# Loading the first chunks' operands and building the gate's first-layer rows in the FIR stage, with shared SBUF space and a store of the inverses in two parts

## What was changed

The tiles `w1b`, `wst`, `tinv` and a flat tile `win` now live across both stages. The FIR's window tile is a view of `win`; in the fused stage `win` holds the chunk operands (`qT`, `kT`, `kv`), the branches and `do`, and the space of `tinv` holds `hid`, `hm`, `bT5`, `h2`, `x2` and `h2T`. In the first stage SyncE loads the operands of the first two groups after the FIR's stores have landed. ScalarE's queue loads the gate's rows, TensorE builds the sums ahead of FIR group 8, and VectorE adds and copies them ahead of inverse column 8. The inverses are stored by eight DMAs, four for the first two groups' chunks and four for the rest, on two semaphores that the fused stage waits for where it needs them. VectorE's `constants()` runs ahead of chunk 4 and without the gate's rows; TensorE's is gone, with two waits ahead of step 6.

```diff
+def chunk_operands(K):
+    win = K.win[:, :]
+    n = NSLOT * 2 * H * GC * CH
+    return (carve(win, 0, (NSLOT, 2, H, GC * CH)), carve(win, n, (NSLOT, 2, H, GC * CH)),
+            carve(win, 2 * n, (NSLOT, 2, GC, C)))
+
+def load_chunk_operands(K, engine, g, landing):
+    qT, kT, kv = chunk_operands(K)
+    s = g % NSLOT
+    for b in range(B):
+        tok = slice(b * L + g * GC * CH, b * L + (g + 1) * GC * CH)
+        for n, x in enumerate((qT, kT)):
+            src = K.qk_d[n].rearrange("k (x d) t -> d (k x) t", d=D)[:, :, tok]
+            engine.dma_start(x[b // 2 * D:(b // 2 + 1) * D, s, b % 2, :, :], src).then_inc(landing.sem, 16)
+        for n in range(2):
+            engine.dma_start(kv[b * CH:(b + 1) * CH, s, n, :, :],
+                             K.qkv_d[1 + n, tok, :].rearrange("(c i) f -> i c f", i=CH)).then_inc(landing.sem, 16)
...
 def long_fir_and_inverses(K):
...
-        vwin = K.sb(st, "vwin", [P, B, WPB, C])
+        vwin = carve(K.win[:, :], 0, (B, WPB, C))
...
         def on_sp():
...
             out(1)
-            sp.wait_ge(s_to.sem, s_to.at(0))
             sp.wait_ge(s_fo.sem, s_fo.at(0))
+            for g in range(NSLOT):
+                load_chunk_operands(K, sp, g, s_pre)
+            sp.wait_ge(s_pre.sem, s_pre.at(0))
...
         def on_act():
...
                 act.dma_start(K.rqt[r, :, :], K.qn_d[b * L:(b + 1) * L, :].rearrange("(c i) h -> i c h", i=CH)).then_inc(s_q.sem, 16)
+            act.dma_start(w1m[0:D, 0, :], a["gW1"][C:C + D, :]).then_inc(s_w1.sem, 16)
+            for n in range(NBR):
+                r = C + 3 * D * n
+                if n:
+                    act.dma_start(w1m[(n % 2) * D:(n % 2 + 1) * D, n // 2, :], a["gW1"][r:r + D, :]).then_inc(s_w1.sem, 16)
+                for s in range(2):
+                    act.dma_start(w1s[:, n, s, :], a["gW1"][r + (s + 1) * D:r + (s + 2) * D, :]).then_inc(s_w1.sem, 16)
+            act.dma_start(K.w1b[:, :, :], a["gW1"][C + 3 * NBR * D:, :].rearrange("(k p) n -> p k n", p=P)).then_inc(s_w1.sem, 16)
             act.wait_ge(s_b.sem, s_b.at(0))
             act.activation(bs[:, :, :], bs[:, :, :], ACT.Sigmoid).then_inc(s_sg.sem, 1)
...
         def on_dve():
...
             for j in range(CH - 1):
                 nc_, ni = j + 1, CH - 1 - j
+                if j == CH // 4:
+                    dve.wait_ge(s_m.sem, s_m.at(0))
+                    dve.tensor_tensor(K.w1b[:, :, :], K.w1b[:, :, :], p1m[:, :, :], ALU.add).then_inc(s_ma.sem, 1)
+                    dve.tensor_copy(K.wst[:, :, :], p1s[:, :, :]).then_inc(s_ma.sem, 1)
...
         def on_pe():
+            def first_layer():
+                pe.wait_ge(s_half.sem, s_half.at(0))
+                pe.wait_ge(s_w1.sem, s_w1.at(0))
+                for k in range(2):
+                    pe.matmul(p1m[:, k, :], half[:, :], w1m[:, k, :], start=True, stop=True)
+                for h in range(H):
+                    for n in range(NBR):
+                        for s in range(2):
+                            c = 2 * NG - 1 - (s * NG + (n // 2) * 2 * H + h * 2 + n % 2)
+                            i = pe.matmul(p1s[:, h, :], pick[:, c:c + P], w1s[:, n, s, :], start=(n + s == 0),
+                                          stop=(n == NBR - 1 and s == 1))
+                i.then_inc(s_m.sem, 1)
+
             for g in range(NG8):
+                if g == 2 * NB:
+                    first_layer()
...
         def on_pool():
...
             pool.wait_ge(s_f.sem, s_f.at(0))
-            pool.dma_start(K.tinv_d.rearrange("u j h i -> (u j h i)").rearrange("(p x) -> p x", p=P), flat).then_inc(s_to.sem, 16)
+            units = K.tinv_d.rearrange("u j h i -> (u j h i)").rearrange("(p x) -> p x", p=P)
+            for landing, first, last in ((K.s_t0, 0, NSLOT * GC // 2), (K.s_t1, NSLOT * GC // 2, P // B)):
+                for b in range(B):
+                    r = slice(b * P // B + first, b * P // B + last)
+                    pool.dma_start(units[r, :], flat[r, :]).then_inc(landing.sem, 16)
...
 def delta_gate_mix(K):
...
             def chunks_in(g):
...
+                if g == NS:
+                    sp.wait_ge(K.s_t1.sem, K.s_t1.at(0))
                 for b in range(B):
                     units = K.tinv_d[b * T + g * GC:b * T + (g + 1) * GC].rearrange("c j h i -> j c (h i)")
-                    sp.dma_start(mp[block(b), s, :, :, :].rearrange("p c h i -> p c (h i)"), units).then_inc(s_in[s].sem, 16)
-                    for n, x in enumerate((qT, kT)):
-                        src = K.qk_d[n].rearrange("k (x d) t -> d (k x) t", d=D)[:, :, b * L + g * GC * CH:b * L + (g + 1) * GC * CH]
-                        sp.dma_start(x[half_of(b // 2), s, b % 2, :, :], src).then_inc(s_in[s].sem, 16)
-                    for n in range(2):
-                        tok = K.qkv_d[1 + n, b * L + g * GC * CH:b * L + (g + 1) * GC * CH, :]
-                        sp.dma_start(kv[block(b), s, n, :, :], tok.rearrange("(c i) f -> i c f", i=CH)).then_inc(s_in[s].sem, 16)
+                    sp.dma_start(mp[block(b), s, :, :, :].rearrange("p c h i -> p c (h i)"), units).then_inc(s_mp[s].sem, 16)
+                if g >= NS:
+                    load_chunk_operands(K, sp, g, s_in[s])
...
+            sp.wait_ge(K.s_t0.sem, K.s_t0.at(0))
             for g in range(NS):
                 chunks_in(g)
-            sp.dma_start(w1m[0:D, 0, :], a["gW1"][C:C + D, :]).then_inc(s_w.sem, 16)
...
...
         # VectorE
             def constants():
...
-                dve.wait_ge(s_m.sem, s_m.at(0, 1))
-                dve.tensor_tensor(w1b[:, :, :], w1b[:, :, :], pX[:, 0:2, :], ALU.add).then_inc(s_ma.sem, 1)
-                for h in range(H):
-                    dve.wait_ge(s_m.sem, s_m.at(0, h + 2))
-                    dve.tensor_copy(wst[:, h, :], pS).then_inc(s_ma.sem, 1)
+                dve.wait_ge(K.s_t1.sem, K.s_t1.at(0))
...
-                if s == 2:
+                if s == GC:
                     constants()
...
         # TensorE
-            def constants():
-                ...
-                for h in range(H):
-                    if h:
-                        pe.wait_ge(s_ma.sem, s_ma.at(0, h + 1))
-                    for n in range(NBR):
-                        for s in range(2):
-                            c = 2 * NG - 1 - (s * NG + (n // 2) * 2 * H + h * 2 + n % 2)
-                            i = pe.matmul(pS, pick[:, c:c + P], w1s[:, n, s, :], start=(n + s == 0), stop=(n == NBR - 1 and s == 1))
-                    i.then_inc(s_m.sem, 1)
-                pe.wait_ge(s_ma.sem, s_ma.at(0))
-                pe.wait_ge(s_tw0.sem, s_tw0.at(0))
...
-                if s == 2:
-                    constants()
+                if s == BEHIND:
+                    pe.wait_ge(s_w.sem, s_w.at(0))
+                    pe.wait_ge(s_tw0.sem, s_tw0.at(0))
```

More of the change, by code:

```diff
@@ L1 @@
+import math
 from contextlib import ExitStack
@@ L29 @@
 R = B * NE
+NG = H * NBR
+GC, NSLOT = 4, 2
+NEW = P - CH
+WPB = -(-L // NEW)
 EPS_LN, EPS_L2, EPS_RMS = 1e-5, 1e-6, 1e-5
@@ L132, in row, with carve @@
         return self.rows[:, n, t // TPB, :]
+def carve(flat, at, shape):
+    n = math.prod(shape)
+    names = [f"d{i}" for i in range(len(shape))]
+    return flat[:, at:at + n].rearrange(f"p ({' '.join(names)}) -> p {' '.join(names)}", **dict(zip(names, shape)))
+def chunk_operands(K):
[14 more added lines that the diff above has]
+                             K.qkv_d[1 + n, tok, :].rearrange("(c i) f -> i c f", i=CH)).then_inc(landing.sem, 16)
 def modulation(K):
@@ L626, in long_fir_and_inverses @@
 def long_fir_and_inverses(K):
-    pe, dve, act, pool, sp = K.pe, K.dve, K.act, K.pool, K.sp
+    pe, dve, act, pool, sp, a = K.pe, K.dve, K.act, K.pool, K.sp, K.a
     with ExitStack() as st:
@@ L631, in long_fir_and_inverses @@
         NG8, NQ = C // G, P // CH
-        NEW = P - CH
-        WPB = -(-L // NEW)
         COLS = NEW + STRIP
@@ L636, in long_fir_and_inverses @@
         NS = UNITS * H // P
-        vwin = K.sb(st, "vwin", [P, B, WPB, C])
+        vwin = carve(K.win[:, :], 0, (B, WPB, C))
         band = K.sb(st, "band", [P, NB, G, COLS])
         amat = K.sb(st, "amat", [P, NS, CH, CH])
-        tinv = K.sb(st, "tinv", [P, 2, CH, H, CH])
+        tinv = K.tinv
+        w1m = K.sb(st, "w1m", [P, 2, P])
+        w1s = K.sb(st, "w1s", [D, NBR, 2, P])
+        half = K.sb(st, "half", [P, P])
+        pick = K.sb(st, "pick", [D, P + 2 * NG - 1])
         prod = K.sb(st, "prod", [P, NS * CH * CH // 4])
@@ L647, in long_fir_and_inverses @@
         pn = K.ps(st, "pn", [P, 2, H, CH])
+        p1m = K.ps(st, "p1m", [P, 2, P])
+        p1s = K.ps(st, "p1s", [P, H, P])
         flat = tinv[:, :, :, :, :].rearrange("p u j h i -> p (u j h i)")
@@ L655, in long_fir_and_inverses @@
         s_q, s_qe, s_qs, s_nr = p.dma(1, B), p.sig(), p.sig(), p.sig(1, 2)
-        s_tn, s_f, s_fo, s_to = p.sig(), p.sig(1, 2 * (CH - 1)), p.dma(1, 4 * B), p.pool_dma()
```

(65 more changed lines are left out.)

## The program it belongs to

```python
def _delta_rule(q, k, v, beta, chunk=32):
    ...
    A = -jnp.tril(jnp.einsum('bhncd,bhned->bhnce', kb, k), -1)
    T = solve_triangular(eye - A, jnp.broadcast_to(eye, A.shape), lower=True)
    u = T @ v
    w = T @ kb
    def step(S, inp):
        qi, ki, ui, wi = inp
        attn = jnp.tril(qi @ ki.transpose(0, 1, 3, 2))
        u_i = ui - wi @ S
        o_i = qi @ S + attn @ u_i
        return (S + ki.transpose(0, 1, 3, 2) @ u_i, o_i)
    ...

def _gate(hidden, branches, W1, b1, W2, b2, temp, eps_floor):
    def stats(p):            # mean, root mean square, maximum, each broadcast over the 64 of p
        ...
    head_in = jnp.concatenate([hb] + [stats(p) for p in branches] + list(branches), -1)
    hmid = jax.nn.gelu(head_in @ W1 + b1, approximate=False)
    ...

branches = [_fir(v, fir_s), _fir(v, fir_l), delta_o, v]
w = _gate(x, branches, gW1, gb1, gW2, gb2, temp, eps_floor)
o = sum((w[..., i:i + 1] * branches[i] for i in range(4)))
```

## Baseline

| | |
|---|---|
| time, median of 3 runs | 2104.33 us (2098.6 to 2108.16) |
| profiled execution: time, span | 2108.59 us, 2106.8 us |
| PE busy, share of the span | 1393.7 us, 66% |
| VectorE (DVE) busy | 1504.7 us, 71% |
| ScalarE (ACT) busy | 1022.1 us, 49% |
| GpSimd (POOL) busy | 540.9 us, 26% |
| granted TensorE clock, mean | 0.795 |

### Profiler output for the unedited kernel

One profiled execution on the slowest core, in us unless ns is written; L12 is line 12 of the kernel. 1 busy time (PEld: TensorE's weight loads), 2 busy tenths in 40 slices (PEclk: granted clock), 3 DMA queues, 4 the chain that ended last, 5 costly groups with the idle time before them and its releaser, 6 DMA issues. The chain is left out here.

```text
span 2106.8 us, 45772 instructions
## 1 busy us (share of the span) xinstructions
PE 1393.7 (66%) x17482; PEld 996.8 (47%) x17482; DVE 1504.7 (71%) x3073; ACT 1022.1 (49%) x1945; POOL 540.9 (26%) x438
## 2 busy tenths in 40 slices
PE   3777888883266068999999999999887200462600
PEld 2444555552266057666777666766665200241400
DVE  2788888883599425677777777877775699994046
ACT  0566666672122012567777777877785000342500
POOL 0244444444000000011211111111221000563756
PEclk8899898996578556989999999999996555676855
DMA  7244444436976636655555665563421060231355
GB/s 123 77 151 151 151 151 150 148 124 130 202 165 157 182 60 154 148 135 149 146 145 144 151 145 150 147 154 93 109 66 53 15 199 0 68 90 48 101 152 186
DMA packets 469430, 267.08 MB, mean 127 GB/s; under 512 B 248096, under 2 KB 452000, under 8 KB 468704
## 3 DMA queue, kind: packets, MB, share of 16 engines
q1 hardware_dynamic: 433248, 226.88, 40.8%
q0 software_dynamic: 8416, 21.28, 3.5%
q10 hardware_dynamic: 27552, 16.00, 3.3%
HBM read 151.34 MB, written 112.72 MB: 125 GB/s over the span
## 5 line engine op out<-in xcount | busy, mean ns | idle before, releaser
L1058 POOL TENSOR_TENSOR pr<-br,wk 128x1024 f32<-128x1024 f32 x64 | 135.8, 2121 | 764.2 <-DVE two L1309 598.8
L448 DVE SCALAR_TENSOR_TENSOR acc<-proj,cw,acc 128x512 f32<-128x512 f32 x288 | 271.1, 942 | 59.9 <-ACT acc L412 51.9
L515 PE MATMUL pP<-hT,wqkv 128*128 128x512 f32 x384 | 215.8, 691 | 66.0 <-ACT acc L412 51.5
L1758 ACT ACTIVATE hgT<-pT,scT 128x128 f32<-128x128 f32 x128 | 51.6, 453 | 263.0 <-PE pT L1740 262.9
L802 PE MATMUL pf<-vwin,band 128*96 128x88 f32 x512 | 79.3, 333 | 94.3 <-DMA band<-taps_d 94.3
L515 PEld LDWEIGHTS pP<-hT,wqkv 128*128 128x128 f32 x384 | 73.7, 213 | 132.0 <-ACT acc L412 57.1
L1158 DVE SCALAR_TENSOR_TENSOR xx<-pU,nrk,kv 128x128 f32<-128x128 f32 x256 | 77.4, 344 | 79.8 <-PE pU L1366 75.0
L1475 PE MATMUL pM<-bT,w1b 128*128 128x512 f32 x256 | 132.1, 642 | 0.0
L802 PEld LDWEIGHTS pf<-vwin,band 128*96 128x96 f32 x512 | 78.4, 198 | 95.1 <-DMA vwin<-qkv_d 50.8
L1366 PEld LDWEIGHTS pU<-state,kq 64*64 64x64 f32 x2048 | 85.8, 149 | 51.9 <-issue 47.7
L1093 ACT ACTIVATE bT<-pX 128x512 f32<-128x512 f32 x128 | 76.4, 597 | 67.8 <-PE pX L1433 67.6
(11 more groups left out here) (226 smaller groups left out, 3789.5 us busy)
## 6 DMA issues: line engine op xcount, KB each, us to landing
qkv_d<-tm SPq DMA_DIRECT2D x48, 512.0 KB, 3.0
qk_d<-sil SPq DMA_DIRECT2D x32, 512.0 KB, 3.9
kv<-qkv_d SPq DMA_DIRECT2D x128, 128.0 KB, 3.3
br<-qkv_d SPq DMA_DIRECT2D x128, 128.0 KB, 3.0
xw<-in_x SPq DMA_DIRECT2D x16, 512.0 KB, 4.8
hT_d<-hT SPq DMA_DIRECT2D x16, 512.0 KB, 3.7
band<-taps_d SPq DMA_DIRECT2D x128, 64.0 KB, 2.1
qT<-qk_d SPq DMA_DIRECT2D x64, 128.0 KB, 3.2
```

Of the source, the lines that this page charges most:

```text
L448: dve.scalar_tensor_tensor(acc[:, m % 2, :], proj[:, m, at:at + WIN], cw[:, m, tap:tap + 1], acc[:, m % 2, :], ALU.mult, ALU.add).then_inc ...
L515: i = pe.matmul(pP[:, m % 2, :], wqkv[:, k, m // 2, (m % 2) * P:(m % 2 + 1) * P], hT[:, t % 2, k, :], start=(k == 0), stop=(k == KT - 1))
L1058: pool.tensor_tensor(pr[:, :, :, :, :].rearrange("p k h n d -> p (k h n) d"), groups(t), wk[:, t // GT % 2, t % GT, :, :, :].rearrange("p ...
```

## Measured

Run time went up by 0.81%.

The change made the kernel slightly slower, by 0.8%: less than 2%, but the interval of the ratio doesn't reach 1. It takes 2120.24 us (median, 2114.84 to 2128.06) against 2103.87 us (2093.07 to 2114.92) for the kernel before beside it: ratio 1.0081, 95% interval 1.0061 to 1.0100. The forecast was 2074 us with a range of 2062 to 2089.

What follows compares the result with a forecast made beforehand. It took the span between the inverses and the fused stage's first tiles as a chain of waits, no engine full. Sum: -29.9 + 3.5 - 3.4 = -29.8 us, carried to the end, giving 2074 us, range 2062 to 2089.

Steps and rivals of the forecast that it cites:

- the stretch from the last inverse step to the first chunk: Between inverses and fused stage: only the small first store, four loads and their landing remain, 15 us instead of 27.4.
- The forecast's rival: Ahead of the fused stage: 13 loads delay inverses 25 us, first loads wait 8 us more; about 2101 us, same (chance 0.06).
- The loads ahead of the sigmoid: ScalarE's queue, first stage: 13 added loads at about 0.6 us of issue each start the inverses 8 us later.
- The small matmuls: TensorE, FIR stage: the 32 matmuls for the gate's rows fit into its idle 31 us before its ninth group.
- the 1.1 us of adding and copying: VectorE, between inverse steps: adding and copying the gate's rows puts another 1.1 us there.
- The block of constants: Fused stage after two chunks, PE and VectorE standing still: 29.9 us removed, 3.5 us of VectorE's other constants stay behind chunk 3.

## Review

### Why the prediction was wrong

**The main cause.** The change forecast as 30 us faster was 0.8% slower (2120.24 against 2103.87 us) because the 4 MB store of the inverses, cut into parts of 4 and 28 neighbouring partitions, took about 40 us from its first issue instead of 11.6, and no engine passed the barrier before it had ended. From the last inverse step to the barrier's end the trace has 41.5 us instead of 12.4. With one store of all 128 partitions in place of the eight, and the rest of the change kept, the stretch was 12.4 us again and the kernel took 2088.57 us, 0.9877 of the kernel before (0.9811 to 0.9944).

**The step that failed.** The forecast took the store's 11.6 us as a matter of bytes: it gave the stretch from the last inverse step to the first chunk 15 us (27.5 before), since only the small first part and four loads had to land. The trace has 45.0 us, 30 more than forecast. The forecast had GpSimd's eight issues in mind (4.3 us), which are harmless: eight stores that each take all 128 partitions and an eighth of the columns needed 13.8 us to the barrier. It didn't ask which partitions a part covers. Four stores of 32 neighbouring rows needed 22.8 us, with the DMA engines 88% busy and each 32 KB row taking 2.5 us of an engine instead of 1.22. The eight uneven parts needed 41.5 us with the engines 53% busy. So of the 29.1 us that the eight parts add, about 10 come with parts of 32 neighbouring rows and 19 with the uneven cut. The small first part wasn't quick either: in the records of single transfers 16 rows, as many as it has, took about 5 us each, in fours one behind the other, the last until 749.6 us, 21 us after the first issue. Nor did the forecast ask whether the barrier lets anyone start on the first part: it stayed closed until GpSimd's last store had ended.

The four stores of 32 rows moved 186 GB/s, the whole store 350. 14 rows of the eight parts are under way at a time until about 751 us and then 4, where the whole store and the four stores of 32 rows have 16. Why neighbouring rows take longer, and why fewer rows are under way with parts of 4 and 28, isn't shown.

**The forecast's rival** had two parts. It let the first loads wait for the whole second store, at 8 us more: the mechanism was right, the price too mild, since the stretch came out 30 us over the 15 forecast. And it let the loads ahead of the sigmoid delay the inverses by 25 us. Together it put the time at 2101 us (its terms, 17 and 8 us on top of 2074, make 2099). With the same eight stores issued by ScalarE, so that the barrier opened while they were under way, the first chunk still came 41.6 us after the last inverse step, against 45.0 (2116.34 us): beside the slow store the eight small loads took 17.6 us to issue instead of 3.6.

**The loads ahead of the sigmoid** were forecast to delay the inverses by 8 us, 13 issues at 0.6 us, and VectorE did start 6.6 us later. That is near by luck. The 13 issues took 12.2 us on ScalarE's queue (540.9 to 553.1 us), 4.4 us of that for the first; but in this execution the stage began 1.5 us earlier and the four issues ahead of them took 15.9 us instead of 19.9, which varies between 15.7 and 20.2 in the eight traces. With the loads moved behind the root VectorE started 12.0 us earlier. By the trace the delay also cost nothing of its own: at column 8 VectorE stood until 612.8 us for TensorE's sums, whose matmuls waited for the bands and not for these loads, so an earlier start would only have made that wait longer.

**The small matmuls** were to fit into TensorE's idle 31 us ahead of its ninth FIR group. That was misread. The idle time stands ahead of the fifth group, whose bands SyncE loads only after the windows; the matmuls had been placed behind groups five to eight, ran at 605 to 613 us, and VectorE waited 10.45 us for them. With the 1.1 us of adding and copying (forecast 1.1) the inverses ended 17.7 us later instead of 9.1.

**What that delay was worth** is less than it looks. With the loads and VectorE's add and copy moved out of its way the inverses ended at 705.4 us, 22.6 us earlier than in the changed kernel, and the kernel still took 2118.08 us: the store then ran beside SyncE's operand loads, two of which took 16 us to issue. With one whole store as well it took 2093.44 us, no less than with the whole store alone. There the operand loads end last: they start when the FIR's stores have landed, at 708.4 us, and have landed at 742.7 us.

**The block of constants** was forecast as 29.9 us less, with 3.5 us of VectorE's work kept. The first four chunks took 27.8 us instead of 57.3, 29.5 less, as forecast. The kept work runs beside the fifth chunk, which took 8.1 us instead of 6.9; from the fifth chunk to the last the kernel took 2.8 us more in all. Near the forecast's 3.5, but that all of it is this work isn't shown.

**The sum.** In the profiled executions the inverses end 17.7 us later (forecast 9.1), the stretch to the first chunk takes 45.0 us instead of 27.5 (forecast 15), the first four chunks are 29.5 us shorter and the other chunks 2.8 us longer: 8.4 us more up to the last chunk, where the forecast had 29.8 less. Of the 38 us between them the store's stretch is 30 and the late inverses are 8.6.

**What stays open.** The profiled execution after has 10.8 us more between the last chunk and Sinkhorn, at a granted clock of 0.72 instead of 0.78. Of the eight profiled executions of this kernel and its variants four were of the one kind and four of the other, and the kernel before was profiled once, so it isn't laid to the change. Whether the changed kernel meets it more often than the kernel before wasn't tried, and it may be why the medians differ by 16.4 us where the rest of the kernel makes 8.4.

### What to carry to other kernels

Cut a large store of SBUF by columns, not by rows, so that every part covers all 128 partitions: eight parts by columns took 13.8 us to the barrier here, eight by rows 41.5. Price a part by the partitions it covers and not by its bytes alone. Stores alone were tried here, not loads. If it must be by rows, parts of 32 rows had the DMA engines 88% busy and took 22.8 us to the barrier, where parts of 4 and 28 had them 53% busy. Before work is moved into an idle stretch of an engine, look up which instruction that stretch stands in front of, since what is placed behind that instruction runs behind it (here 32 small matmuls ran at 605 to 613 us, after the 30 us of idle time and not in them). When the last arrival at a barrier is taken away, name the next one first: here inverses that ended 20 us earlier gained nothing, because the operand loads ended last.

### What the runs showed of the hardware

- A 32 KB row of SBUF took 1.22 us of a DMA engine when 128 rows went out as one DMA, and 2.5 us when 32 neighbouring rows did (350 and 186 GB/s). With parts of 4 and 28 rows most took 2.6 us and 16, as many as the four small parts hold, about 5 us. The parts of 4 and 28 rows together moved 102 GB/s.
- 16 rows were under way at a time in the store of 128 rows and in stores of 32. With parts of 4 and 28 rows it was 4 and 14.
- Eight column parts with 4 KB per partition were nearly as fast as one store, 13.8 against 12.4 us to the barrier.
- A barrier with stores of GpSimd under way ended just behind the last of them, 36.7 us after the last issue, though no engine had been told to wait for them. With ScalarE's stores under way it opened 0.5 us after the last issue. That one is held and the other not is seen in these two kernels; the reason isn't shown.
- The same eight stores took 22.8 us to issue on ScalarE's queue and 4.3 on GpSimd's. Two loads took SyncE 16 us to issue beside such stores, and 1.1 in the same trace once the stores had ended.
